# Two key tiles for each visit of the context matmuls, and most of the probability adds on GpSimd

### What does this kernel compute?

```python
def _L0_xattn_ref(hidden_q, kv_c, Wq, w_kc_q, w_kc_kv, W_qr, W_kr, Wo):
    ...
    q_hk = (hidden_q @ Wq.T).reshape(b, s, H, K)
    q_big = jnp.einsum('bshk,hkq->bshq', q_hk, w_kc_q)
    kv_rope = kv_c * cos[None] + _rotate_half(kv_c) * sin[None]
    q_r = jnp.einsum('bshq,hqr->bhsr', q_big, W_qr)
    k_r = jnp.einsum('bld,hdr->bhlr', kv_rope, W_kr)
    scores = jnp.einsum('bhsr,bhlr->bhsl', q_r, k_r)
    attn = jax.nn.softmax(scores, axis=-1)
    ctx_c = jnp.einsum('bhsl,bld->bhsd', attn, kv_rope)
    ctx_lat = jnp.einsum('bhsd,hkd->bshk', ctx_c, w_kc_kv)
    out = ctx_lat.reshape(b, s, H * K) @ Wo.T
    return out
...
x = x + _L0_attn_ref(_layernorm(x, axis=-1), ...)
x = x + _L0_xattn_ref(_layernorm(x, axis=-1), ctx_512, ...)
x = x + _L0_ffn_ref(_layernorm(x, axis=-1), ...)
```

### What was edited?

The context matmuls of one quarter come in seven visits instead of thirteen: tiles 0 and 1 in step 3, 2 and 3 in step 5, and so on to 8 and 9 in step 11, 10 and 11 in step 0 of the next quarter, and 12 in step 2. All probability tiles share one ring of six places. GpSimd makes the adds of tiles 1 to 9 of each quarter, VectorE those of 10, 11 and 12 (before, VectorE had seven or eight of the twelve). The 32 chunks follow one plan for all quarters, and one of them may stand between the two score halves. The last tile's context matmul and add take 65 rows, and ScalarE's copy of `p_pv` moves from step 1 to step 2.

```diff
-RING = 4
-LAG = 2
+RING = 6
+PV_AT = {0: ((-1, 10), (-1, 11)), 2: ((-1, 12),), 3: ((0, 0), (0, 1)), 5: ((0, 2), (0, 3)), 7: ((0, 4), (0, 5)), 9: ((0, 6), (0, 7)), 11: ((0, 8), (0, 9))}
+SUM_AT = 2
...
-CHUNK_PLAN = (
-    ((0, 0, 1), (1, 0, 1), (1, 1, 0), (1, 0, 0), (1, 0, 0), (1, 0, 1), (1, 0, 0), (1, 1, 0), (1, 0, 1), (1, 0, 1)),
-    ((0, 2, 0), (1, 0, 1), (0, 0, 0), (1, 0, 0), (0, 0, 1), (0, 1, 0), (1, 1, 0), (0, 1, 2), (1, 0, 1), (1, 0, 1)),
-    ((1, 0, 1), (1, 0, 0), (1, 0, 1), (1, 0, 0), (1, 0, 1), (1, 0, 1), (1, 0, 2), (1, 0, 1), (0, 1, 0), (0, 0, 0)),
-    ((0, 0, 1), (1, 0, 1), (1, 1, 0), (1, 0, 0), (1, 1, 0), (1, 0, 0), (1, 1, 0), (1, 0, 0), (1, 1, 0), (1, 1, 0)),
-)
+CHUNK_PLAN = {1: (0, 0, 2), 2: (1, 1, 2), 3: (1, 1, 2), 4: (1, 1, 1), 5: (1, 1, 2), 6: (1, 1, 0), 7: (1, 1, 2), 8: (1, 1, 1), 9: (1, 1, 2), 10: (1, 1, 0)}
...
-POOL_ADDS = ((2, 4, 5, 8, 10), (2, 4, 5, 8, 10), (2, 5, 8, 10), (2, 4, 6, 8, 10))
+POOL_ADDS = range(1, 10)
+N_POOL = len(POOL_ADDS)
+N_DVE = NK - 1 - N_POOL
...
-        probs = sb("probs", [P, RING + 2, 2 * QC])
+        probs = sb("probs", [P, RING, 2 * QC])
...
-        def slot(q, t):
-            return t % RING if t < NK - 1 else RING + q % 2
+        def slot(b, q, t):
+            return ((b * NQ + q) * NK + t) % RING
...
# GpSimd's add
-                pool.wait_ge(add_done, at(add_done, b, q * (NK - 1) + t - 1))
-                pool.tensor_tensor(acc[q % 2][:, :], acc[q % 2][:, :], probs[:, slot(q, t), :], ALU.add).then_inc(add_done, 1)
+                a = acc[q % 2]
+                if t == 1:
+                    if b or q >= 2:
+                        sb_, sq = before(b, q, 2)
+                        pool.wait_ge(m_full[M_BANK["sum", sb_, sq]], M_NTH["sum", sb_, sq])
+                    pool.tensor_tensor(a[:, :], probs[:, slot(b, q, 0), :], probs[:, slot(b, q, 1), :], ALU.add).then_inc(add_pool, 1)
+                else:
+                    pool.wait_ge(add_pool, at(add_pool, b, q * N_POOL + t - 1))
+                    pool.tensor_tensor(a[:, :], a[:, :], probs[:, slot(b, q, t), :], ALU.add).then_inc(add_pool, 1)
...
# ScalarE's step
-                if t == 1 and not (first(b) and q == 0):
+                if t == 2 and not (first(b) and q == 0):
                     pv_evac(*((b, q - 1) if q else (b - 1, NQ - 1)))
...
# VectorE's add
+                if t == N_POOL + 1:
+                    dve.wait_ge(add_pool, at(add_pool, b, (q + 1) * N_POOL))
+                else:
+                    dve.wait_ge(add_dve, at(add_dve, b, q * N_DVE + t - N_POOL - 1))
                 a = acc[q % 2]
...
+                m = tile_rows(t)
+                dve.tensor_tensor(a[0:m, :], a[0:m, :], probs[0:m, slot(b, q, t), :], ALU.add).then_inc(add_dve, 1)
...
# TensorE's step
-                score_tile(b, bp, q, t)
-                if has_next:
-                    for c in pieces[0]:
-                        chunk(nb, nbp, nq, c)
-                if t >= LAG:
-                    context(b, bp, q, t - LAG)
-                elif has_prev:
-                    context(pb_, pbp, pq, NK - LAG + t)
-                if t == LAG and has_prev:
+                for s in range(2):
+                    score_half(b, bp, q, t, s)
+                    if has_next:
+                        for c in pieces[s]:
+                            chunk(nb, nbp, nq, c)
+                for back, tile in PV_AT.get(t, ()):
+                    if back == 0:
+                        context(b, bp, q, tile)
+                    elif has_prev:
+                        context(pb_, pbp, pq, tile)
+                if t == SUM_AT and has_prev:
                     total(pb_, pq)
                 if has_next:
-                    for c in pieces[1]:
+                    for c in pieces[2]:
                         chunk(nb, nbp, nq, c)
```

More of the change, by code:

```diff
@@ L57 @@
 CH_AT = (0, 400, 800, L - CH)
-RING = 4
-LAG = 2
+RING = 6
+PV_AT = {0: ((-1, 10), (-1, 11)), 2: ((-1, 12),), 3: ((0, 0), (0, 1)), 5: ((0, 2), (0, 3)), 7: ((0, 4), (0, 5)), 9: ((0, 6), (0, 7)), 11: ((0, 8), (0, 9))}
+SUM_AT = 2
 NPC = 32
-CHUNK_PLAN = (
[4 rows of a table removed]
-)
-PIECES = {}
[L72 to L79, removed]
+CHUNK_PLAN = {1: (0, 0, 2), 2: (1, 1, 2), 3: (1, 1, 2), 4: (1, 1, 1), 5: (1, 1, 2), 6: (1, 1, 0), 7: (1, 1, 2), 8: (1, 1, 1), 9: (1, 1, 2), 10: (1, 1, 0)}
+PIECES = {}
+_c = 0
+for _t, _places in CHUNK_PLAN.items():
+    PIECES[_t] = []
+    for _n in _places:
+        PIECES[_t].append(tuple(range(_c, _c + _n)))
+        _c += _n
+assert _c == NPC
 PIECES_END = 10
@@ L92, in ring_uses @@
             for t in range(NK):
-                pieces = PIECES.get((q, t), ((), (), ())) if nb < NB else ((), (), ())
+                pieces = PIECES.get(t, ((), (), ())) if nb < NB else ((), (), ())
                 if t == 0 and nb < NB:
                     uses.append(("qp", nb, nq))
-                uses += [("mx", nb, nq, c) for c in pieces[0]]
-                if t == LAG and (b or q):
+                uses += [("mx", nb, nq, c) for c in pieces[0] + pieces[1]]
+                if t == SUM_AT and (b or q):
                     uses.append(("sum", b, q - 1) if q else ("sum", b - 1, NQ - 1))
-                uses += [("mx", nb, nq, c) for c in pieces[1]]
+                uses += [("mx", nb, nq, c) for c in pieces[2]]
                 if t == NK - 2 and nb < NB:
                     uses.append(("nmT", nb, nq))
-                uses += [("mx", nb, nq, c) for c in pieces[2]]
     return uses + [("sum", NB - 1, NQ - 1)]
@@ L107 @@
 M_NTH = {use: i // M_BANKS + 1 for i, use in enumerate(ring_uses())}
-POOL_ADDS = ((2, 4, 5, 8, 10), (2, 4, 5, 8, 10), (2, 5, 8, 10), (2, 4, 6, 8, 10))
-ADD_PLACE = ((1, 1, 1, 1, 1, 1, 1, 1, 1, 1, 1, 1, 1), (1, 1, 1, 1, 1, 1, 1, 1, 1, 1, 1, 1, 1), (1, 1, 1, 1, 1, 1, 1, 1, 1, 1, 1, 1, 1), (1, 1, 1, 1, 1, 1, 1, 1, 1, 1, 1, 1, 1))
+POOL_ADDS = range(1, 10)
+N_POOL = len(POOL_ADDS)
+N_DVE = NK - 1 - N_POOL
 A_USES = [("x1T", 0), ("kT", 1), ("qT", 0), ("v", 1)]
@@ L321, in decoder @@
         p_ready = [sem(f"p_ready{s}", NQ * NK) for s in range(2)]
-        pv_done, add_done = sem("pv_done", NQ * NK), sem("add_done", NQ * (NK - 1))
+        pv_done = sem("pv_done", NQ * NK)
+        add_pool, add_dve = sem("add_pool", NQ * N_POOL), sem("add_dve", NQ * N_DVE)
         pv_out, ctx_ready = sem("pv_out", NQ), sem("ctx_ready", NQ)
@@ L503, in _ @@
                 pool.memset(kv[i][:, NK - 1, :], 0.0).then_inc(cst, 1)
-            pool.memset(probs[:, RING:RING + 2, :], 0.0).then_inc(cst, 1)
             pool.memset(vs[:, :, :, :], 0.0).then_inc(cst, 1)
@@ L595, in step @@
                     q_copy_high(nb, nq)
-                if t - 1 in POOL_ADDS[q]:
+                if t - 1 in POOL_ADDS:
                     add(b, q, t - 1)
@@ L611, in step @@
                     rope(b + 1, 1 - bp, ROPE_AT[n])
-            pool.wait_ge(cst, 16)
+            pool.wait_ge(cst, 15)
             pool.wait_ge(tab_loaded, 64)
@@ L753, in step @@
                 has_next = not (last(b) and q == NQ - 1)
[L755 to L763, removed]
+                g = (b * NQ + q) * NK + t
+                if g >= RING:
+                    gq, gt = divmod(g - RING, NK)
+                    act.wait_ge(pv_done, at(pv_done, 0, g - RING + 1))
+                    if gt <= N_POOL:
+                        act.wait_ge(add_pool, at(add_pool, 0, gq * N_POOL + max(gt, 1)))
+                    else:
+                        act.wait_ge(add_dve, at(add_dve, 0, gq * N_DVE + gt - N_POOL))
                 m = tile_rows(t)
@@ L766, in step @@
                     act.wait_ge(sc_full[s], at(sc_full[s], b, q * NK + t + 1))
-                    act.activation(probs[0:m, slot(q, t), s * QC:(s + 1) * QC], p_sc[0:m, s, :], ACT.Exp).then_inc(p_ready[s], 1)
+                    act.activation(probs[0:m, slot(b, q, t), s * QC:(s + 1) * QC], p_sc[0:m, s, :], ACT.Exp).then_inc(p_ready[s], 1)
                 if t == 0 and has_next:
                     q_highs(nb, nq)
-                if t == 1 and not (first(b) and q == 0):
+                if t == 2 and not (first(b) and q == 0):
                     pv_evac(*((b, q - 1) if q else (b - 1, NQ - 1)))
-                if t == LAG and not (first(b) and q == 0):
+                if t == SUM_AT and not (first(b) and q == 0):
                     sums_out(*((b, q - 1) if q else (b - 1, NQ - 1)))
@@ L785, in pv_evac @@
                 evac(ctx_raw[:, :], p_pv[:, :]).then_inc(pv_out, 1)
-            act.wait_ge(cst, 16)
+            act.wait_ge(cst, 15)
             for n, (dst, m) in enumerate(((wqT, 0), (wkT, 0), (wvT, 0))):
@@ L1039, in step @@
                 has_prev = not (first(b) and q == 0)
-                pieces = PIECES.get((q, t), ((), (), ()))
+                pieces = PIECES.get(t, ((), (), ()))
                 n = q * NK + t
@@ L1046, in step @@
                     add(pb_, pq, NK - 1)
-                adds = t >= 2 and t - 1 not in POOL_ADDS[q]
-                if adds and ADD_PLACE[q][t] == 0:
```

(29 more changed lines are left out.)

### What did one profiled run look like?

The page is one execution under the profiler, slowest core; times in us unless marked ns, Lnnn a source line. Parts: engine busy times, 40 slices in busy tenths (PEclk is TensorE's granted clock), DMA queues, the critical chain, the costliest instruction groups (busy, mean ns, idle before and its releaser), DMA issues.

```text
span 1891.8 us, 23253 instructions
## 1 busy us (share of the span) xinstructions
PE 1690.2 (89%) x7915; PEld 973.4 (51%) x7930; DVE 1217.2 (64%) x2071; ACT 854.5 (45%) x1946; POOL 693.3 (37%) x468
## 2 busy tenths in 40 slices
PE   6888998988999798988989889998989889897994
PEld 3555565545555365545555456454655456554542
DVE  4216756776666856777567766777567775677743
ACT  2542464435543454434644355434544355444441
POOL 3111543353334443352424443352433534342240
PEclk8997999999999999999999999998999999999997
DMA  7200000000000000000001000000000000000000
GB/s 181 77 20 14 7 1 7 21 6 12 7 6 21 6 7 7 21 7 12 7 1 27 1 12 7 6 21 12 1 7 21 6 12 7 4 9 1 18 7 11
DMA packets 59472, 30.11 MB, mean 16 GB/s; under 512 B 39644, under 2 KB 55004, under 8 KB 59356
## 3 DMA queue, kind: packets, MB, share of 16 engines
q1 hardware_dynamic: 59356, 28.63, 5.8%
HBM read 26.12 MB, written 2.23 MB: 15 GB/s over the span
## 4 chain that ended last, share of the span: by engine, by line
PE 58%; DVE 17%; issue 11%; POOL 7%; ACT 4%; DMA 2%; SPq 0%; POOLq 0%; DVEq 0%; ACTq 0%
PE p_pv L1335 14%; PE p_mx L1307 8%; PE p_sc L1326 8%; PE p_sc L1327 7%; DVE pmax L1005 4%; PE p_side L1142 4%; PE p_mx L1296 3%; DVE acc L1028 3%; POOL acc L576 3%; DVE xn L864 3%; PE p_side L1151 2%; PE p_side L1184 1%; PE p_mx L1344 1%; DVE qm L923 1%; PE p_side L1285 1%
## 5 line engine op out<-in xcount | busy, mean ns | idle before, releaser
L767 ACT ACTIVATE probs<-p_sc 128x512 f32<-128x512 f32 (+1 forms) x832 | 452.6, 598 | 462.8 <-PE p_sc L1327 395.6
L1005 DVE TENSOR_REDUCE pmax<-p_mx 128x1 f32<-128x402 f32 x1024 | 534.2, 567 | 187.6 <-PE p_mx L1307 186.4
L576 POOL TENSOR_TENSOR acc<-acc,probs 128x1024 f32<-128x1024 f32 x152 | 360.5, 2372 | 395.4 <-DVE acc L1028 241.6
L1335 PE MATMUL p_pv<-probs,kv 128*64 128x512 f32 x1664 | 455.2, 626 | 0.0
L1326 PE MATMUL p_sc<-Q,K 128*128 128x512 f32 (+1 forms) x832 | 362.8, 436 | 1.4 <-issue 1.1
L1307 PE MATMUL p_mx<-K,Q 128*128 128x402 f32 x1024 | 313.5, 387 | 50.6 <-DVE pmax L1005 46.7
L1327 PE MATMUL p_sc<-Q,K 128*128 128x512 f32 (+1 forms) x832 | 334.2, 402 | 0.0
L1307 PEld LDWEIGHTS p_mx<-K,Q 128*128 128x128 f32 x1024 | 180.1, 192 | 223.9 <-issue 117.0
L1028 DVE TENSOR_TENSOR acc<-acc,probs 128x1024 f32<-128x1024 f32 x200 | 270.9, 1354 | 32.6 <-POOL acc L576 26.6
L1326 PEld LDWEIGHTS p_sc<-Q,K 128*128 128x128 f32 (+1 forms) x832 | 155.8, 187 | 97.0 <-issue 44.5
L553 POOL TENSOR_TENSOR ps<-ps,s_inv 128x512 f32<-128x512 f32 x96 | 112.9, 1176 | 229.6 <-DVE s_inv L913 229.3
(11 more groups left out here) (203 smaller groups left out, 1749.9 us busy)
## 6 DMA issues: line engine op xcount, KB each, us to landing
sums<-r_dram SPq DMA_DIRECT2D x64, 128.0 KB, 2.8
kv_in<-in_ctx_dram SPq DMA_DIRECT2D x8, 384.0 KB
x_in<-in_x_dram SPq DMA_DIRECT2D x8, 256.0 KB, 3.1
out_dram<-xn SPq DMA_DIRECT2D x8, 256.0 KB, 2.2
qm<-in_L_ffn_w_gate_dram SPq DMA_DIRECT2D x2, 512.0 KB, 4.6
probs<-in_L_xattn_Wq_dram SPq DMA_DIRECT2D x8, 128.0 KB, 2.3
probs<-in_L_xattn_Wo_dram SPq DMA_DIRECT2D x8, 128.0 KB, 2.4
ctxT<-in_L_xattn_Wq_dram SPq DMA_DIRECT2D x8, 128.0 KB, 2.2
```

Source lines behind the costliest of these rows:

```text
L576: pool.tensor_tensor(acc[q % 2][:, :], acc[q % 2][:, :], probs[:, slot(q, t), :], ALU.add).then_inc(add_done, 1)
L767: act.activation(probs[0:m, slot(q, t), s * QC:(s + 1) * QC], p_sc[0:m, s, :], ACT.Exp).then_inc(p_ready[s], 1)
L1005: dve.tensor_reduce(pmax[q % 2][:, c // 4, c % 4:c % 4 + 1], m_bank("mx", b, q, c)[:, 0:CH], AX.X, ALU.max).then_inc(m_out[M_BANK["mx", b, ...
L1335: ins = pe.matmul(p_pv[s * DC:(s + 1) * DC, :], kv[bp][:, t, 0:DC], probs[:, slot(q, t), s * QC:(s + 1) * QC], start=t == 0, stop=t == NK ...
```

### How fast was the old version?

| | before |
|---|---|
| median of 3 runs | 1896.59 us (1895.4 to 1898.29) |
| profiled execution, its own time | 1893.52 us |
| span of its profile | 1891.8 us |
| granted TensorE clock, mean | 0.952 |
| PE busy | 1690.2 us (89%) |
| PE weight load busy | 973.4 us (51%) |
| DVE busy | 1217.2 us (64%) |
| ACT busy | 854.5 us (45%) |
| POOL busy | 693.3 us (37%) |
| chain that ended last | PE 58%, DVE 17%, issue 11%, POOL 7%, ACT 4%, DMA 2% |

### What was expected?

TensorE was taken to bound the steps without ticks, VectorE to be the busier in the feed-forward stretch. Of 66 us for dropped visits about half, 33 us, was kept and the rest taken as even: 1863 us, range 1838 to 1890.

### Faster or slower?

The kernel now needs 4.6% more time.

The kernel after takes 1981.35 us (1980.56 to 1985.13) against 1895.99 us before: 85 us slower, ratio 1.0456 with an interval of 1.0444 to 1.0469. The forecast was 1863 us, faster.

The account below looks back on a forecast made before the run.

Parts of the forecast that it names:

- VectorE loses four to five adds a quarter, I take the rest as even: Feed-forward ticks: VectorE loses 4 to 5 adds of 1.35 us a quarter, the chunk plan takes some back; remainder even.
- a dropped visit gives 0.345 us: Context matmuls: going into and out of a visit costs 0.345 us; 192 dropped visits give 66 us if TensorE bounded every step.
- most of the saving goes in the self-attention ticks: About 14 of 52 steps: without a visit, TensorE waits for GpSimd's add and normalisation, 3.55 us, losing most of the saving.
- The strongest way to the other side: GpSimd adds delay normalisations and tile 10's add, TensorE awaits maxima: 2.3 us a quarter beyond the gain, 1905 us; slower: 0.09.

### Why was the prediction wrong?

**The main cause.** GpSimd's additional adds in the first two quarters of each batch element made TensorE wait more, and behind such waits it ran at its lower clock. With the old share of the adds in these two quarters alone, and everything else as after, the kernel took 1909.8 us in place of 1981.4: 71.5 of the 85 us of loss. They cost that much only together with the paired visits: with single visits and everything else as after, the kernel took 1917.9 us. The profiles of the first two have the same 7930 matmuls and differ by 73.7 us: 47.0 us are matmuls that took longer, 26.7 us are more idle time of TensorE. Two things make it idle:

- An add holds VectorE's short SBUF operations until it ends. A 128x1 multiplication that took 0.16 us at this place in the kernel before took 2.01 us beside an add of 2.35 us and ended with it, and TensorE's next chunk, whose bank VectorE frees behind it, waited 2.88 us. All waits for chunk maxima together were 56.9 us against 48.0 with the old share in the two quarters.
- An add stands in front of a normalisation in GpSimd's own order. In the first self-attention steps, at the end of the second quarter, TensorE waited 2.64 us for it in one batch element. Over the kernel it waited 37.4 us for normalisations against 19.2.

No run removed one of the two and kept the other.

**The larger part of that cost was the clock.** The mean granted clock fell from 0.952 to 0.921 of 2.4 GHz, that is, more time was spent at 1.2 GHz. With 25 zero-weight matmuls added in three of the waits of each batch element the clock was 0.955, and the kernel took 1944.8 us: 37 us faster with more work. TensorE's own matmuls then took what they took with the old share of the adds in the two quarters; the 35 us that remain to those 1909.8 us are the added matmuls' own time, 45 us, less 10 us of idle time.

**The step "VectorE loses four to five adds a quarter, I take the rest as even" failed.** The prediction found VectorE busy for 12.79 of 13 us in the feed-forward stretch, took adds off it there, let the new chunk plan take some back, and put what the moved adds do beside that at nothing. In the first two quarters they cost 71.5 us. VectorE's adds fell by 187 us (from 310.6 to 123.2), but its busy time by 137 only; the multiplication above and the three layer norms, held more often or for longer, took 100 us in place of 68. In the window of steps 13 to 23 VectorE was busy for 38.4 us before and 38.3 us after: five adds of 6.2 us in all had left, and the held operations took 3.2 us more and the chunk maxima 1.8, which is most of it. The prediction checked GpSimd's total, which was indeed loose (50% busy), and not what a GpSimd instruction does to VectorE while it runs. The trace of before had shown it: in seven of eight batch elements one of the two multiplications took 0.16 us and the other 1.96, and layer norm passes took between 0.4 and 2.4 us. The Trainium skill, page "SBUF — State Buffer", section "Summary: rules for kernel authors", advises to schedule whichever of the two is off the critical path when both share the port. The numbers of this case fit it: GpSimd's adds had 2% of the chain that ended last, VectorE 14%, and the adds had started first.

**The step "a dropped visit gives 0.345 us" was right for the visit and wrong for the step.** The prediction read 0.345 us for going into and out of a visit of context matmuls from single visits at the end of the kernel; for six dropped visits that is 2.07 us a quarter. The fourth quarter, which has no ticks, took 36.21 us before and 34.90 us after in one batch element, both at full clock: 1.31 us. With pairs and the old chunk plan it took 35.6 us, so there only 0.6 us came of it. These rows of the timeline after show a step that has no visit any more:

```profile
1282.64 0.34 PE L1294 MATMUL p_mx<-K,Q 128*128 128x402 f32 x1
1282.93 0.50 PE L1311 MATMUL p_sc<-Q,K 128*128 128x512 f32 x1
1283.27 0.39 PE L1312 MATMUL p_sc<-Q,K 128*128 128x512 f32 x1
```

The score matmul starts 0.29 us behind a chunk, where others follow after 0.18 or 0.19, and the matmul after it follows after 0.34 us where 0.23 is usual: 0.22 us lost. The load of its weights had waited 0.33 us for ScalarE's exponentials, which free the bank of the scores. Two such steps, one with a pair and one without, took 5.22 us against 5.36 before for the same matmuls (1.40 + 3.82 against 2.39 + 2.97), a gain of 0.14. The gain and the 0.22 us lost make 0.36, near the 0.345 read. The Trainium skill, page "TensorEngine Tiling (Array Packing)", section "Key Properties", says that a change of the tiling mode drains TensorE. The 0.345 us for each visit of 64-column matmuls among 128-column ones are in keeping with it, though no run here varied the mode alone.

**The step "most of the saving goes in the self-attention ticks" was too mild.** It had the right mechanism, a short step against a chain, and stopped at zero. With the pairs, ring and 65 rows alone, adds and plans as before, the kernel took 1919.2 us: 24 us slower, where the prediction's sum had a gain of 33 us. The stretch of the self-attention ticks was 80.3 us in it against 77.2 before. The dropped visits did save time on TensorE, which was busy for 1674.2 us against 1690.2, but it was idle for 42 us more. Its self-attention scores waited 11.7 us for ScalarE over the kernel, against 2.6 in the kernel before, and also 2.6 in the kernel after with single visits. Its waits for GpSimd's normalisation, the one chain that the prediction named, were 15.1 us against 8.8. The explanation that fits is that a single visit in each step had been the work that TensorE did while the chain ran: together in every second step, the visits make one step longer than the chain needs and one shorter, and the shorter one waits.

**The parts don't add up, and each one taken back hides the others.** From 1981.4 us, single visits alone gave 63 us, the old share of adds 66, the old chunk plans 37: together 166 us of a loss of 85. Added one by one to the kernel before, both with the ring of six and the 65 rows, pairs cost 24 us and adds 20; the new plan was not tried alone. The 41 us over these 44 would then be waits of different parts that together bring the lower clock more often. That is an argument from the clocks (0.944 to 0.950 with one or two parts taken back, 0.921 with all three in), not shown by a run of its own. In steps 13 to 23 a batch element took 53.4 us before, 54.6 with the pairs alone, 58.0 with the adds alone, and 65.2 with everything.

**The strongest way to the other side** that the prediction named was right in part and priced too low. It said that the nine GpSimd adds would delay the normalisations and VectorE's add of tile 10, and that the new plan would make TensorE wait for maxima, 1905 us in all. That sum, 2.3 us in each of 32 quarters, is 74 us; it gives 1905 only against the full gain of 66 us, and 1937 against the 33 us that the prediction kept. The normalisations did come late: TensorE waited 37.4 us for them after, against 8.8 before. Of the 29 us more, 18 lay in the second quarter. In the third, where most of the self-attention ticks are, nine adds cost nothing on balance: TensorE waited 10.7 us there for normalisations with them and 6.9 us with the pairs alone, but the stretch of the self-attention ticks took 80.0 us against 80.3. VectorE's wait for GpSimd before its adds fell, from 26.6 to 17.8 us. The chunk plan that doesn't fit the ticks cost 37 us when the other two parts were in, and about nothing otherwise: 1917.9 us against 1916.4 with single visits and the new adds, 1915.4 against 1919.2 with pairs and the old adds. What the price left out altogether was the lower clock behind the waits.

**Left open:** whether the ring of six or the 65 rows have a share in the 24 us of the pairs; they weren't tried alone. Nor is it shown how the added idle time would divide the clock's 47 us between VectorE's held chain and the late normalisations.

### What carries over to other kernels?

Before moving work from VectorE to GpSimd, look at which VectorE instructions will run beside it and whether they are on the path: a short operation with a mean far over its minimum in the trace is already being held. A saving read per visit holds only if the step it leaves is still longer than the chains around it, so count what the thinned step has to wait for. Count also what stands in GpSimd's own order behind a long add. Price TensorE's idle time with the clock behind it: here 27 us more of waiting came with 47 us of slower matmuls, and adding matmuls to the waits told that the clock was a cause.

### What did the runs show of the hardware?

- 25 matmuls with zero weights for each batch element, placed in waits, raised the mean granted clock from 0.921 to 0.955 and took 37 us off the kernel. Matmuls with zero weights were enough to keep the clock up. Two matmuls of 128x512 in bf16 took 1.08 us at the lower clock and 0.60 at the full one.
- A VectorE multiplication of 128x1 took 2.01 us beside a GpSimd add, 0.16 us without. All 14 that took over 0.9 us in the kernel after ended within 0.02 us of the end of a GpSimd add. A layer norm pass of 128x256 took 0.40 us at its shortest; the longest of the 16, 4.65 us, ran beside a row of five GpSimd operations.
- The GpSimd adds themselves didn't change: 2372 ns in the mean before, 2369 after, with 104 more of them in this form. It goes the other way round too: a GpSimd operation of 128x2 that began 0.17 us behind a VectorE add took 1.10 us in the kernel before and ended 0.08 us after it; in the kernel after, with no such add beside it, it took 0.22 us.
- Two context tiles in one visit took 1.94 us in the kernel after; from a single one of 1.08 and a triple of 2.79 it had been worked out as 1.935.
